# Products of the identity on TensorE ahead of eleven steps of a two-layer transformer kernel

**Trace summary.** How to read it: one execution, slowest core, us unless ns; L and a number is a source line. 1 busy time by engine, 2 the same in 40 slices (tenths; PEclk the granted TensorE clock), 3 DMA queues, 4 the chain that set the end, 5 groups by cost and what they waited for, 6 DMA issues and landing times.

```text
span 1181.3 us, 20026 instructions
## 1 busy us (share of the span) xinstructions
PE 1100.4 (93%) x6910; PEld 744.8 (63%) x6910; DVE 791.2 (67%) x1607; ACT 838.7 (71%) x1951; POOL 444.9 (38%) x367
## 2 busy tenths in 40 slices
PE   2999998998989999999999999999999999999955
PEld 1667675666756666566666657766676666767454
DVE  6665757888478865788657765676648765585354
ACT  2788866679658786587966878687768778678601
POOL 3654446975379663896107300030002100020021
PEclk8899999999999999999999989999999999999976
DMA  7024210010000000001011063000000000000000
GB/s 197 10 68 135 82 63 28 10 29 27 11 19 19 27 19 20 10 19 46 19 37 41 24 110 53 15 31 21 28 19 28 19 19 19 19 19 19 28 1 9
DMA packets 48580, 41.82 MB, mean 35 GB/s; under 512 B 21217, under 2 KB 34401, under 8 KB 48481
## 3 DMA queue, kind: packets, MB, share of 16 engines
q1 hardware_dynamic: 47904, 39.50, 12.1%
q10 hardware_dynamic: 576, 1.05, 0.3%
HBM read 33.98 MB, written 6.55 MB: 34 GB/s over the span
## 4 chain that ended last, share of the span: by engine, by line
PE 74%; DVE 11%; POOL 9%; ACT 4%; issue 2%; DMA 0%; DVEq 0%; ACTq 0%; POOLq 0%
PE o_bank L1022 18%; PE s_pair L988 14%; PE pj_bank L999 14%; PE pj_bank L867 5%; PE pj_bank L1034 5%; PE pj_bank L868 4%; PE pj_bank L869 4%; POOL rot_b L792 3%; PE pj_bank L1068 2%; DVE negmax L1466 2%; PE pj_bank L1084 2%; DVE h_f L1415 2%; ACT arena L1225 2%; POOL cqT L794 2%; POOL rot_a L794 1%
## 5 line engine op out<-in xcount | busy, mean ns | idle before, releaser
L1466 DVE TENSOR_REDUCE negmax<-s_pair 128x2 f32<-128x1024 f32 x256 | 302.8, 1216 | 124.2 <-PE s_pair L988 123.3
L1225 ACT ACTIVATE arena<-s_pair,negmax 128x512 f32<-128x512 f32 x512 | 348.1, 704 | 43.0 <-DVE negmax L1466 41.6
L1235 ACT COPY arena<-pj_bank 128x512 f32<-128x512 f32 x512 | 267.5, 599 | 92.0 <-PE pj_bank L999 91.7
L999 PEld LDWEIGHTS pj_bank<-ident,arena 128*128 128x128 f32 x2048 | 224.6, 140 | 63.5 <-ACT arena L1225 41.2
L999 PE MATMUL pj_bank<-ident,arena 128*128 128x128 f32 x2048 | 259.3, 276 | 4.1 <-DVE rot_b L1448 2.5
L1022 PE MATMUL o_bank<-arena,v_sb 128*64 128x512 f32 x1024 | 236.3, 604 | 0.0
L792 POOL TENSOR_TENSOR rot_b<-rot_b,rope_cs 128x512 f32<-128x512 f32 x96 | 124.3, 1294 | 138.3 <-DVE rot_b L1448 138.2
L822 POOL TENSOR_TENSOR c_probs<-c_probs,c_negmax 128x512 f32<-128x512 f32 x32 | 34.0, 1064 | 353.0 <-DVE c_negmax L1495 353.0
L1022 PEld LDWEIGHTS o_bank<-arena,v_sb 128*64 128x64 f32 x1024 | 68.7, 138 | 135.5 <-issue 134.9
L988 PE MATMUL s_pair<-k_hi,q_hi 64*128 64x512 f32 x512 | 120.4, 458 | 13.8 <-POOL k_lo L810 9.2
L1225 ACT ACTIVATION_READ_ACCUMULATOR arena<-s_pair,negmax 128x1 f32 x512 | 112.7, 220 | 0.0
(11 more groups left out here) (171 smaller groups left out, 1667.0 us busy)
## 6 DMA issues: line engine op xcount, KB each, us to landing
r_sb<-r_s SPq DMA_DIRECT2D x128, 128.0 KB, 2.9
stage<-w SPq DMA_DIRECT2D x11, 256.0 KB, 3.1
vw_s<-x_new SPq DMA_DIRECT2D x8, 256.0 KB, 2.4
vw<-vw_s SPq DMA_DIRECT2D x32, 64.0 KB, 2.4
arena<-w ACTq DMA_DIRECT2D x4, 256.0 KB, 4.5
x_sb<-x SPq DMA_DIRECT2D x4, 256.0 KB, 3.3
cqT<-w SPq DMA_DIRECT2D x2, 512.0 KB, 9.8
wo<-w SPq DMA_DIRECT2D x2, 512.0 KB, 9.0
```

Source lines behind the costliest of these rows:

```text
L999: ins = pe.transpose(pj("t", g, i)[:, t * P:(t + 1) * P], probs[:, g % 2, t, head, kt * P:(kt + 1) * P], ident[:, :])
L1225: act.activation(probs[:, g % 2, t, head, :], scores("sm", g, t)[:, head, :], ACT.Exp, bias=negmax[:, g % 2, t, head:head + 1], accum_out= ...
L1235: act.copy(probsT[:, i // 2, i % 2, :], pj("t", g, i)).then_inc(S["pt_made"], 1)
L1466: dve.tensor_reduce(negmax[:, g % 2, t, :], scores("sm", g, t)[:, :, :], AX_X, ALU.max, negate=True).then_inc(S["max_made"], 1)
```

**Old kernel.**

- time, median of 3 runs: 1182.78 us (1180.08 to 1183.16)
- the profiled execution's own time: 1183.1 us
- its span: 1181.3 us
- TensorE (PE) busy: 1100.4 us, 93%
- VectorE (DVE), ScalarE (ACT), GpSimd (POOL) busy: 791.2, 838.7, 444.9 us
- chain of work that ended last, by engine: PE 74%, DVE 11%, POOL 9%, ACT 4%, issue 2%
- granted TensorE clock, mean of the span: 0.971
- granted clock, 20 to 30 and 30 to 40 us: 0.68, 0.64
- granted clock, 40 to 50 and 50 to 60 us: 1.00, 1.00
- granted clock, 1120 to 1130 us: 1.00
- granted clock, 1130 to 1140, 1140 to 1150 us: 0.64, 0.67
- granted clock, 1150 to 1160, 1160 to 1170 us: 0.50, 0.50
- granted clock, 1170 us to the end: 0.95
- TensorE busy, 1130 to 1140, ... 1160 to 1170 us: 2.08, 6.83, 4.88, 4.39 us of 10 each

**Reference program.**

```python
h = _ada_ln(x, t, n1_w, n1_b)
x = _attn(h, h, q1, k1, v1, o1_w, o1_b, H) + x          # softmax(q k^T / 8) v, 512 x 512 scores per head
h = _ada_ln(x, t, n2_w, n2_b)
x = _attn(h, context, q2, k2, v2, o2_w, o2_b, H) + x    # 32 context rows
h = _ada_ln(x, t, n3_w, n3_b)
p = h @ ff_w1 + ff_b1
a, gate = jnp.split(p, 2, axis=-1)
x = (a * jax.nn.gelu(gate, approximate=False)) @ ff_w2 + ff_b2 + x
```

**Patch.** Plain fp32 products of the 128 x 128 identity with itself, whose result in `s_pair[0]` nobody reads, are put into TensorE's stream: 7 ahead of the first turn, 15 ahead of the first queries, 50 ahead of the first scores; and in the last unit 17 ahead of the second and of the third turn, 7 ahead of the first cross scores, of each of the four parts of the cross output, and of the first hidden projection. Those of the last unit wait first for the last exponentials of the scores.

```diff
--- before.py
+++ after.py
@@ -848,6 +848,7 @@
         @block.tensor
         def _(pe):
             pe.wait_ge(id_made, 2)
+            first_hidden = next(s for s in plan.steps if s[0] in ("gate", "up") and s[1] == UNITS - 1)
 
             def claim(*step):
 
@@ -861,6 +862,17 @@
                 old = plan.before(*step)
                 if old:
                     pe.wait_ge(S["exp_made"], at("exp_made", "exp", old[1], 2 * old[2] + 1))
+
+            def keep_busy(n):
+
+                for _ in range(n):
+                    pe.matmul(s_pair[0][:, 0, 0:P], ident[:, :], ident[:, :], start=True, stop=True)
+
+            def keep_busy_at_end(u, n):
+
+                if u == UNITS - 1:
+                    pe.wait_ge(S["exp_made"], at("exp_made", "exp", UNITS * PAIRS - 1, 2 * QT - 1))
+                    keep_busy(n)
 
             def three(out, a_hi, a_lo, b_hi, b_lo):
 
@@ -937,6 +949,10 @@
 
             def turn_norm(u, n):
 
+                if n:
+                    keep_busy_at_end(u, 17)
+                elif u == 0:
+                    keep_busy(7)
                 pe.wait_ge(S["xn_made"], at("xn_made", "normalise", u, n))
                 claim("turn", u, n)
                 x = xn if n == 0 else xn2
@@ -954,6 +970,10 @@
             def project(step, u, name, chunk):
 
                 norm = {"q": 0, "k": 0, "cq": 1, "f": 2}[name]
+                if step == ("q", 0):
+                    keep_busy(15)
+                if step[0] in ("gate", "up") and step == first_hidden:
+                    keep_busy_at_end(u, 7)
                 pe.wait_ge(*norm_lows(u, norm))
                 if chunk % 4 == 0:
                     need_weight(u, name, chunk * P)
@@ -977,6 +997,8 @@
 
             def score_rows(g, t):
 
+                if (g, t) == (0, 0):
+                    keep_busy(50)
                 if t == 0:
                     for x in ("q", "k"):
                         name, *by = lows(x, g)
@@ -1039,6 +1061,8 @@
             def cross_scores(u, i):
 
                 li, b = layer(u)
+                if i == 0:
+                    keep_busy_at_end(u, 7)
                 claim("cs", u, i)
                 out = pj("cs", u, i)
                 if li == 0:
```

**Forecast.** TensorE was taken as always busy at its upper clock mid-kernel, gains coming only from slow products behind waits: 1182.8 - 3.3 (tail) - 0.6 (start) = 1178.9 us, 8 times in 10 between 1175.5 and 1183.0.

**Effect.** Faster: a run takes 0.5% less time than it did.

The changed kernel takes 1174.74 us (median of 5 runs, 1174.65 to 1178.15), the kernel before beside it 1180.74 us (5 runs, 1180.08 to 1183.16). The ratio is 0.995, 95% interval 0.9935 to 0.9965: 5.9 us less, between 4.1 and 7.7. The profiled execution after took 1174.65 us, its span is 1172.9 us, and the mean granted clock rose from 0.971 to 0.994.

What follows compares the result with a forecast made beforehand.

Steps and rivals of the forecast that it cites:

- TensorE always at its upper clock in the middle: Middle of the kernel: TensorE is always busy at its upper clock, so nothing changes there.
- The tail, forecast 4.0 and cut to 3.3: Last unit: projections 1.9, turns 1.0, first cross scores 0.8, last cross outputs 0.3; sum 4.0 us, 3.3 allowed.
- the two turns: Last unit's tail: each turn of 1.12 us gives back about 0.5, together 1.0 us.
- the first cross scores: Last unit's tail: they give 0.8 us, like any three slow products.
- the last cross outputs: Last unit's tail: 3.78 becomes 1.9, but seven products of 1.6 us stand between the two parts, so 0.3.
- the hidden projections: Last unit's tail: nine slow projections from 1166.72 to 1170.59 take half of 3.87 us, 1.9 saved.
- The cut: Tail's 4.0 us lowered to 3.3, as the clock may fall in one of the cross-attention's longer waits.
- The start, forecast 0.6: Kernel start: half of 9 us slow work could come back, first scores some 2 us late; net 0.6 us gained.
- GpSimd's rotation: Kernel start, behind the late first scores: rotation on GpSimd takes over as the limit; net 0.6 us gained.
- The way to the other side, 1185 us: Start: clock low through the first twenty-two products, first scores 6 us late, 1185 us; chance of slower 0.08.
- The base: Time of the kernel before, from which the forecast subtracted its gains: 1182.8 us.

**Why the prediction was wrong: the right mechanism, the start too small, the base too high.**

The forecast was 1178.9 us (1175.5 to 1183.0), 3.9 us off a base of 1182.8; measured were 1174.74 us, 5.9 us off a base of 1180.74 by the ratio 0.995 (4.1 to 7.7). The same kernel timed again took 1177.01 us, within the range, and 4.5 us less than the kernel before beside it (2.8 to 6.3): how far the first time lies below the forecast is in part scatter. The main cause of the outcome is the one argued: TensorE's clock stays up where the engine used to wait and come back at half rate. From 1130 us to the end the granted clock is 1.00 after, where it was between 0.50 and 0.67 up to 1170 us, and the last unit's tail, from its output product to the end, takes 54.9 us instead of 58.3. The products in the tail alone gave 5.1 us (3.7 to 6.6), which is all or nearly all of what the whole change gave in its two comparisons (5.9 and 4.5).

The forecast began with TensorE always at its upper clock in the middle. It is not: the granted clock of the kernel before is 0.83 to 0.87 from 180 to 190, 330 to 340 and 470 to 480 us and 0.80 from 690 to 700 us. The change puts nothing there, so the sum does not suffer by it, but the time scatters by it.

**The tail, forecast 4.0 and cut to 3.3 for falls of the clock: the mechanism right, the number right by luck.** By the trace the two turns (transposes of normalised rows) gave 0.92 (forecast 1.0: 1.12 to 0.66 us each), the first cross scores 0.69 (0.8: 1.66 to 0.97 until VectorE takes them up), the last cross outputs 0.16 (0.3: 3.82 to 3.66 until the residual is added), the hidden projections 1.67 (1.9: 7.37 to 5.70). That is 3.4: every term somewhat smaller than forecast. The cut stood for something else, a fall of the clock in the cross-attention's waits. In the changed kernel the clock did not fall there, and in a run with 40 products ahead of the first scores, where it did, the third part of the output still started on time. That 3.3 meets 3.4 is luck. What was missed is that the cold tail has no fixed length: with the products at the start alone it took 59.3 us, with fourteen slow records of the hidden projections instead of nine.

**The start, forecast 0.6: the step that failed.** It held that the first scores come some 2 us late, that half of the 9 us of slow work behind them could come back, and that GpSimd's rotation (the rotary embedding of queries and keys) takes over as the limit, so that only 0.6 us is left. The first scores were 1.57 us late. But from them to the third tile of scores it took 6.50 us (29.77 to 36.27) instead of 10.23 (28.20 to 38.43): 3.73 us came back, 2.16 net, and no other engine took them away. The way to the second pair of heads' scores leads over the first pair's softmax: the third tile's maxima on VectorE, its exponentials on ScalarE, and the turns of the probabilities on TensorE, which wait for the last exponentials. Exponentials and turns in the kernel before:

```profile
40.70 0.69 ACT L1225 ACTIVATE arena<-s_pair,negmax 128x512 f32<-128x512 f32 x1 [0.71 <-DVE negmax L1466]
...
42.87 2.99 PE L999 MATMUL pj_bank<-ident,arena 128*128 128x128 f32 x20 [0.80 <-ACT arena L1225]
```

And after, each 2.14 us earlier:

```profile
38.56 0.68 ACT L1250 ACTIVATE arena<-s_pair,negmax 128x512 f32<-128x512 f32 x1
...
40.73 2.98 PE L1021 MATMUL pj_bank<-ident,arena 128*128 128x128 f32 x20 [0.80 <-ACT arena L1250]
```

The rotation of the second pair did not become the limit, because it hangs on TensorE too: its query projection stands behind the first scores, and started at 32.93 us instead of 33.59 and ran at the upper clock. GpSimd began 1.3 us earlier, a 0.92 us wait within its row of operations went away, and its last operation ended 0.4 us ahead of the second pair's scores, as before the change. These are its operations in the kernel before (start us, us, engine, line, tiles):

```profile
36.67 1.29 POOL L792 TENSOR_TENSOR rot_b<-rot_b,rope_cs 128x512 f32<-128x512 f32 x1 [8.62 <-DVE rot_b L1448]
...
44.07 1.28 POOL L810 TENSOR_TENSOR k_lo<-rot_a,k_hi 128x512 fp32r<-128x512 f32 x1 [0.92 <-ACT k_hi L1211]
```

And after:

```profile
35.35 1.29 POOL L792 TENSOR_TENSOR rot_b<-rot_b,rope_cs 128x512 f32<-128x512 f32 x1 [7.39 <-DVE rot_b L1473]
...
41.93 1.29 POOL L810 TENSOR_TENSOR k_lo<-rot_a,k_hi 128x512 fp32r<-128x512 f32 x1
```

The second pair's scores came 2.15 us earlier, and the products at the start alone, timed, gave 2.4 us (1.3 to 3.4). With 40 products instead of 50 ahead of the first scores, which end before the data comes, the first scores came another 1.99 us earlier and the second pair's 1.93, and the kernel took 1172.91 us (ratio 0.9925 to the kernel before, where fifty products had 0.995 and 0.9962): the overrun was on the path, no other engine hid it.

**The way to the other side, 1185 us, did not happen.** It wanted the clock low through the first twenty-two products (7 and 15). It was low through the first seven; the fifteen behind took 3.5 us in the changed kernel's profile and 4.2 in a second one.

**The base.** The forecast subtracted from 1182.8 us, the median of three executions; two more brought it to 1180.74. The kernel before scatters from 1179.6 to 1183.2 us, and a part of that may be the same clock: behind one wait of 2.9 us in the middle, a stretch took 6.44 us in its profile and 4.33 to 6.44 in those of the changed kernels. With the traced 3.4 and 2.2 us off 1180.74 the sum would have been 1175.1, and off the 1182.2 of the largest set (15 runs) 1176.6.

**Left open.** The two parts' gains, 2.4 and 5.1 us, do not add up to the whole's 4.5 to 5.9. In the run with the tail's products alone the clock happened to come up early at the start, and reached what the products at the start reach; how often it does so in executions without them was not counted. So the start's 2.2 us is what one execution with a late rise lost, and 2.4 us (1.3 to 3.4) the gain over many as timed. Open too is why forty products, and the tail without the products between the parts of the cross output, came out 4.4 and 2.8 us below the repeat of the whole change by the ratios, where the traces show 1.9 and 1.2.

**What to carry to other kernels.**

Where TensorE's clock falls in a wait and the engine returns on the critical path, unused products in the wait gave back nearly half the time of the records that had run slow (eight records 2.08 to 1.16 us, a turn 1.12 to 0.66). Such a gain can be summed from the slow stretches' rows: 4.0 us in the tail, where the trace then had 3.4. Before another engine is named as the next limit, look at what that engine itself waits for: here it was TensorE, and the gain went through. Fit the products into the wait: what overran was paid (1.9 us for ten products too many, 1.2 of 1.6 us for seven set between two parts whose data came close together). Take the base from many executions when the change is worth half a per cent, and compare traces stretch by stretch, since a stretch that the change doesn't touch can differ by 2 us.

**What the runs showed of the hardware.**

The clock's fall and rise did not fall on the same place in executions of the same instructions. At the start without unused products it was up by 32 us in one execution and slow until 37 in another (second pair's scores at 43.63 and 45.79 us). Behind the same wait of 2.9 us it was up at once (stretch of 4.33 us), low for a while (4.98 to 5.19) or low for nearly the whole stretch (6.44, in two kernels); the whole change itself showed 4.33 and 4.98. Of the hidden projections' records nine ran slow in one execution and fourteen in another. A shorter wait went with a fall too: TensorE waits 2.03 us for VectorE ahead of a turn at 184 to 187 us, and the granted clock from 180 to 190 us is 0.87 before, 0.83 after and 0.67 without the products between the parts of the cross output.

The Trainium skill, in "TensorE: Matmul & The Clock Gate", section "What's actually happening", says that "the default state is throttled, and activity releases the throttle", and that the number of slow matmuls varies between runs of one kernel. These traces agree: the first seven unused products of the kernel after ran slow (14 records in 3.3 us), and the same instructions had nine and fourteen slow records in the tail and five slow microseconds more or less at the start.

The granted clock of the first 20 us reads 1.00 in the kernel before, while its projections start every 0.43 us (17.08, 17.51, 17.93 us), as they do later where the clock reads 0.50; the rate of the records, not that figure, tells the level there. In the run with the tail's products alone it reads 1.00 up to 50 us, though the scores from 28.35 to 30.62 us start 0.43 us apart and run at the lower clock.
